# Mixer stage of a two-layer kernel: rows centred before the projection, evictions shared with ScalarE, tree sums, and five products per tile added on VectorE

## The chip, the core and the metric

The kernel runs on one core of one Trainium2 chip, as one program. The metric is the device time of the program in microseconds (us), lower is better. Three timed runs of the kernel before gave 3177.76, 3185.28 and 3185.59 us; the median is 3185.28 us.

## What is computed

The reference is a two-layer network on 8 x 512 tokens of 256 channels. Layer 0 is a selective state-space block followed by a mixture of experts; layer 1 is the "mixer" that this change edits, followed by a second mixture of experts. Cut to layer 1's mixer:

```python
Tl, Bs, Dm = query.shape                    # 8 positions, 512 sequences, 256 channels
qkv = query @ Wqkv.T + bqkv
q, k, v = jnp.split(qkv, 3, axis=-1)        # 16 heads of 16 channels each
...
Xc = X - X.mean(-1, keepdims=True)          # q, k centred over the 8 positions
Yc = Y - Y.mean(-1, keepdims=True)
c = jnp.einsum('bhiT,bhjT->bhij', Xc, Yc)   # 16x16 per head, summed over 8 positions
sx = (Xc * Xc).sum(-1, keepdims=True)
sy = (Yc * Yc).sum(-1)[..., None, :]
corr = jnp.clip(c / jnp.sqrt(sx * sy), 0.0, 1.0)
corr = jax.nn.softmax(corr, axis=-2)
attn = jnp.einsum('bhtd,bhde->bhte', vh, corr)
out = attn.transpose(2, 0, 1, 3).reshape(Tl * Bs, Dm) @ Wout.T + bout
```

Before it stand a gated residual and a layer norm, behind it another gated residual, a layer norm, and the router's logits.

## The kernel before

`program` runs eight stages one after the other, with a barrier between them: `setup`, `mamba`, `route` and `experts` of layer 0, `mixer`, `route` and `experts` of layer 1, `last`. Only `mixer` (line 1101) is touched. In the profile it lies between 1771 and 2560 us.

`mixer` works on four tiles of 128 sequences (one sequence per partition) by 8 positions. `rounds` (L1169) is a software pipeline: round `s` does the attention of tile `s`, the entry of tile `s + 1` (`nxt`) and the output of tile `s - 1` (`prv`). A prologue, which has only the entry of tile 0, comes first, and an epilogue, which has only the output of tile 3, last. Every engine has its own `body` whose order is written out by hand; the engines meet on semaphores alone.

**The attention of a tile** is 32 products. Products 0 to 15 (`pair`, L1385) are q times k: for one half of the heads and one position, a 128x2048 block of all channel pairs, on VectorE. Products 16 to 31 (L1390) are v times the softmax numerator. Each goes into one of four buffers `prod`, and TensorE adds it into PSUM by four matmuls with the identity (`add`, L1509), called a group here. A product waits until the group that last read its buffer, four products back, is done (L1380). Products 0 to 7 fill banks 0 to 3, 8 to 15 banks 4 to 7, 16 to 31 banks 0 to 3. `clip` (L1394) takes each half of the correlations out of PSUM, ScalarE does the `exp` (L1269), and product 16 waits for both. `softmax_sums` (L1398) is one strided reduction over i, `attention` (L1409) divides by it when all groups are in.

**The entry of the next tile**: `combine`, `gate_rows`, `add_rows` and a layer norm; TensorE transposes the rows (`turn_entry`), ScalarE evicts them into `hT` with the modulation (L1259), TensorE projects them to q, k, v, one position at a time, in `qkv` (L1490, banks 4/5 and 6/7 in turn), VectorE evicts q and k with their bias (L1351) and v with its bias (L1352) in `qkv_rows`. Then come `centre` (L1358 a strided reduction over the 8 positions, L1360 the subtraction), the squares on ScalarE (L1291), `lengths` (L1365, a strided reduction), a logarithm and an exponential on ScalarE (L1294, L1296), and `scale_qk` (L1369).

**The order.** VectorE's `body` (L1447) loops over n = 0 to 35, does product n, and then the steps whose place is n. The table that sets it is

```python
entry += [(21 + t // 2, lambda b, t=t: qkv_rows(b, t)) for t in range(TQ)] + [(26, centre), (29, lengths), (31, scale_qk)]
own = [(12, lambda b: clip(b, 0)), (15, lambda b: clip(b, 1)), (17, softmax_sums), (18, softmax_inverse), (NPR + 1, attention)]
```

TensorE's `body` (L1540) puts `turn_entry` before group 18 and two positions of `qkv` before each of the groups 19 to 22, the layer norm's transposes of the tile before ahead of group 13 and its logits ahead of group 15, and `output` (transposes and output projection, L1537) behind group 31. Groups go in the order of the products; a group that waits holds up all that stands behind it on TensorE.

## Time and profile before

| what | value |
|---|---|
| median of 3 timed runs | 3185.28 us (3177.76 to 3185.59) |
| the profiled execution | 3186.91 us, its span 3184.8 us, 2.1 us around it |
| mean granted TensorE clock | 0.916 of full |
| busy over the whole span | TensorE 83%, VectorE 75%, ScalarE 47%, GpSimd 33% |
| `mixer` in the span | about 1771 to 2560 us |

A share of busy time over the whole span says little about one stage, since the stages have different limits. The stretch of the mixer has to be read by itself: windows for who is busy, a timeline for who waits. In the order of time, its rounds begin at 1869.2, 2026.6, 2197.9 and 2371.5 us, with product 0 of the tile. A row of a timeline names the instruction's start, its length, and in brackets how long the engine was idle before it and who ended that. TensorE's matmuls of 32-bit numbers leave two records each, so one group of four matmuls is x8 in a row.

### The profile page before, as it was taken

How to read it: one execution, taken by the hardware profiler on the slowest of the kernel's cores; microseconds unless marked ns; L12 is line 12 of the kernel's file. 1: busy time of each engine (PE TensorE's matmuls, PEld its weight loads, DVE VectorE, ACT ScalarE, POOL GpSimd, SP SyncE). 2: the span in 40 equal slices, each digit the busy share in tenths (PEclk: the TensorE clock that was granted, in tenths of full speed). 3: DMA queues.
4: the chain of work that ended last, by engine and by line, in shares of the span. 5: the costliest groups of instructions: out<-in, count | busy, mean ns of one | idle time of the engine just before them, and what ended most of it. 6: DMA issues, size and time to landing. Idle time of an engine off the chain costs nothing. (4 is left out here: it accounts for less than half of the span.)

```text
span 3184.8 us, 36282 instructions
## 1 busy us (share of the span) xinstructions
PE 2639.6 (83%) x12216; PEld 1742.4 (55%) x12216; DVE 2397.0 (75%) x2227; ACT 1512.7 (47%) x2276; POOL 1050.1 (33%) x625
## 2 busy tenths in 40 slices
PE   5889899898988664799999459989898659999970
PEld 2334344343433222799999324444444349999970
DVE  1399999999999996677777277979777566777754
ACT  1554554555554431588888212222311117888850
POOL 0155556655565663322221330221000032222226
PEclk8999999999999986799999779999899859999995
DMA  3145555454555541576676500020101026776646
GB/s 108 54 133 146 133 150 158 130 152 126 156 136 145 151 129 50 183 242 237 228 233 218 177 27 27 28 65 27 40 0 40 13 91 212 239 238 230 233 156 190
DMA packets 285784, 432.33 MB, mean 136 GB/s; under 512 B 28592, under 2 KB 186544, under 8 KB 285696
## 3 DMA queue, kind: packets, MB, share of 16 engines
q1 hardware_dynamic: 250848, 373.60, 39.0%
q0 software_dynamic: 13632, 37.24, 3.4%
q10 hardware_dynamic: 21216, 20.45, 1.8%
q8 instruction: 39, 0.64, 0.1%
q14 instruction: 49, 0.40, 0.0%
HBM read 385.02 MB, written 46.20 MB: 135 GB/s over the span
## 5 line engine op out<-in xcount | busy, mean ns | idle before, releaser
L552 POOL TENSOR_TENSOR mam_w<-mam_w,mam_bc 128x1024 f32<-128x1024 f32 x256 | 601.6, 2350 | 578.2 <-DVE mam_wp L463 578.2
L469 DVE TENSOR_TENSOR_SCAN mam_w<-mam_dA,mam_wp 128x1024 f32<-128x1024 f32 x256 | 585.5, 2287 | 41.0 <-ACT mam_dA L361 11.0
L581 PE MATMUL mam_yacc<-mam_w,keep_ident 128*128 128x512 f32 x1024 | 510.6, 624 | 110.0 <-POOL mam_w L552 108.9
L1509 PE MATMUL mix_bank<-mix_prod,keep_ident 128*128 128x512 f32 x1024 | 470.2, 618 | 75.9 <-DVE mix_prod L1390 40.5
L1042 PE MATMUL ex_hp<-ex_xTs,ex_w1s 128*128 128x256 f32 x3744 | 462.2, 283 | 11.2 <-issue 7.8
L1042 PEld LDWEIGHTS ex_hp<-ex_xTs,ex_w1s 128*128 128x128 f32 x3744 | 454.3, 191 | 12.4 <-issue 8.2
L1042 PE MATMUL ex_yp<-ex_w2s,ex_hids 128*128 128x256 f32 x3744 | 459.3, 282 | 0.7 <-DVE ex_w2s L1002 0.7
L1042 PEld LDWEIGHTS ex_yp<-ex_w2s,ex_hids 128*128 128x128 f32 x3744 | 445.4, 189 | 1.1 <-DVE ex_w2s L1002 1.1
L932 POOL DMA_INDIRECT ex_xin<-s_h,keep_source x156 | 195.6, 1254 | 676.3 <-PE ex_tp L1052 646.8
L581 PEld LDWEIGHTS mam_yacc<-mam_w,keep_ident 128*128 128x128 f32 x1024 | 191.0, 196 | 387.8 <-POOL mam_w L552 194.7
L361 ACT ACTIVATE mam_dA<-mam_delta,mam_a_neg 128x511 f32<-128x511 f32 x512 | 332.5, 711 | 142.3 <-DVE mam_w L469 138.4
L1509 PEld LDWEIGHTS mix_bank<-mix_prod,keep_ident 128*128 128x128 f32 x1024 | 201.2, 199 | 329.3 <-issue 254.4
L463 DVE TENSOR_TENSOR mam_wp<-mam_du,mam_bc 128x1024 f32<-128x1024 f32 x256 | 331.5, 1295 | 19.9 <-issue 2.2
L971 ACT ACTIVATE ex_hid<-ex_hp,ex_b 128x256 f32<-128x256 f32 x624 | 257.9, 464 | 153.5 <-PE ex_hp L1042 153.5
L1022 DVE TENSOR_TENSOR ex_hids<-ex_hid,ex_hids 128x512 fp32r<-128x512 f32 x312 | 208.6, 689 | 113.1 <-ACT ex_hids L977 113.1
L998 DVE TENSOR_TENSOR ex_w1s<-ex_w,ex_w1s 128x2048 fp32r<-128x2048 f32 x78 | 178.8, 2293 | 102.8 <-ACT ex_w1s L946 102.8
L623 PE MATMUL mam_fb<-mam_xs,mam_w_conv 128*128 128x512 f32 x512 | 238.7, 592 | 3.5 <-ACT mam_raw L367 3.5
L1002 DVE TENSOR_TENSOR ex_w2s<-ex_w,ex_w2s 128x2048 fp32r<-128x2048 f32 x78 | 178.8, 2292 | 77.9 <-ACT ex_w2s L950 77.9
L1097 POOL DMA_INDIRECT mix_y<-s_ybuf,keep_get x64 | 106.7, 1668 | 392.7 <-DVE mix_xn L1327 329.4
L977 ACT ACTIVATE ex_hids<-ex_hid 128x512 fp32r<-128x512 f32 x312 | 197.4, 633 | 14.3
L946 ACT ACTIVATE ex_w1s<-ex_w 128x2048 fp32r<-128x2048 f32 x78 | 148.2, 1900 | 90.2 <-DMA ex_b<-in_b 90.2
L725 POOL TENSOR_SCALAR rt_tile_id<-keep_iota,rt_tile 128x78 fp32r<-128x78 f32 x64 | 43.2, 686 | 389.9 <-DVE rt_tile L827 389.9
(224 smaller groups left out, 2789.0 us busy)
## 6 DMA issues: line engine op xcount, KB each, us to landing
ex_w<-in_w SPq DMA_DIRECT2D x156, 1024.0 KB, 6.1
mam_bc<-s_bc SPq DMA_DIRECT2D x256, 512.0 KB, 4.8
s_ybuf<-ex_y ACTq DMA_DIRECT2D x78, 256.0 KB, 3.9
ex_b<-in_b SPq DMA_DIRECT2D x78, 128.0 KB, 5.8
mam_x<-in_x SPq DMA_DIRECT2D x8, 512.0 KB, 6.5
mam_xres<-in_x SPq DMA_DIRECT2D x8, 512.0 KB, 7.3
mam_rep<-s_modrow SPq DMA_DIRECT2D x8, 512.0 KB, 8.0
s_x<-mam_x SPq DMA_DIRECT2D x8, 512.0 KB, 5.7
```

Source lines behind the costliest of these rows:

```text
L361: ins = nc.scalar.activation(dA[q % 4][:, m, 1:], delta[par][:, m0 + m, 1:], ACT.Exp, scale=a_neg[:, m0 + m, n:n + 1])
L463: nc.vector.tensor_tensor(wp[:, :, :], du[par][:, m0:m0 + 2, :], bn, ALU.mult).then_inc(bu_ok.sem, 1)
L469: nc.vector.tensor_tensor_scan(w[q % 4][:, :, :].rearrange("p m t -> p (m t)"), dA[q % 4][:, :, :].rearrange("p m t -> p (m t)"), wp[:, :, ...
L552: nc.gpsimd.tensor_tensor(w[q % 4][:, :, :], w[q % 4][:, :, :], cn, ALU.mult).then_inc(hc_ok.sem, 1)
L581: ins = nc.tensor.matmul(yacc[:, m, :], ident[:, :], w[q % 4][:, m, :], start=False, stop=(q % NS == NS - 1))
L623: ins = nc.tensor.matmul(bank[kind, i][0:rows, :], todo[n][0], todo[n][1], start=(n == 0), stop=(n == len(todo) - 1))
L932: pool.indirect_dma_start(xin[t % 2][:, s, :], None, io[f"h{ly}"], bass.IndirectOffsetOnAxis(ap=keep["source"][:, c:c + 1], axis=0)).then_ ...
L971: ins = nc.scalar.activation(hid[par][:, 2 * i + m, :], hp[i][:, m, :], ACT.Gelu, bias=b1[par][:, 2 * i + m:2 * i + m + 1])
L977: nc.scalar.activation(hids[par][:, HI, 2 * i:2 * i + 2, :], hid[par][:, 2 * i:2 * i + 2, :], ACT.Copy).then_inc(h_hi.sem, 1)
L1022: V.tensor_tensor(hids[par][:, LO, 2 * i:2 * i + 2, :], hid[par][:, 2 * i:2 * i + 2, :], hids[par][:, HI, 2 * i:2 * i + 2, :].bitcast(F32) ...
L1042: mm = nc.tensor.matmul(out, a(i), b(j), start=(n == 0), stop=(n == 3 * len(terms) - 1))
L1509: mm = nc.tensor.matmul(bank[:, b0 + i, :], ident[:, :], prod[n % 4][:, 512 * i:512 * (i + 1)], start=a, stop=z)
```

## The change

Five edits, all in `mixer`:

- **Centring moves ahead of the projection.** `centre` sums `hT` over the 8 positions by three additions, and writes `hT` less the mean into a new tile `hTc`; q and k are projected from `hTc`, v from `hT`. The bias of q and k is left out, since it cancels in the centring. In VectorE's table `centre` goes from place 26 to 20, and TensorE's `qkv` waits for it.
- **q and k are evicted by ScalarE** (eight copies of 128x512); VectorE evicts v alone. `qkv` on TensorE starts one group later, ahead of groups 20 to 23, and `qkv_rows` one place later.
- **`lengths` becomes three additions, `softmax_sums` four**, each waiting for the one before; the softmax tree is kept in `squares`, so the squares wait for it.
- **Five pairs of products are added on VectorE**: 10 with 11, 18 with 19, 21 with 22, 24 with 25, 27 with 28. TensorE has 27 groups per tile in place of 32. A product whose buffer was last used by the first of a pair waits for the pair's sum in place of a group.

```diff
+        PAIRED = (10, 18, 21, 24, 27)
+        SUMS = NPR - len(PAIRED)
...
+                    if s is not None:
+                        act.wait_ge(prod_ok.sem, prod_ok.at(s, sums(NPC - 1)))
+                    for t in range(TQ):
+                        act.wait_ge(qkv_mm.sem, qkv_mm.at(nxt, t + 1))
+                        nc.scalar.activation(qk[:, t, :], bank[:, 4 + 2 * (t % 2), :], ACT.Copy).then_inc(qk_ok.sem, 1)
...
+            def centre(s):
+                dve.wait_ge(hT_ok["entry"].sem, hT_ok["entry"].at(s))
+                V.tensor_tensor(hTc[:, :, 0:4, :], hT[:, :, 0:4, :], hT[:, :, 4:8, :], ALU.add).then_inc(msum.sem, 1)
...
+                V.tensor_tensor(hTc[:, :, 4:6, :], hTc[:, :, 0:2, :], hTc[:, :, 2:4, :], ALU.add).then_inc(msum.sem, 1)
...
+                V.tensor_tensor(mean[:, :, :], hTc[:, :, 4, :], hTc[:, :, 5, :], ALU.add).then_inc(msum.sem, 1)
...
+                for k in range(KD):
+                    ins = V.scalar_tensor_tensor(hTc[:, k, :, :], mean[:, k, :].unsqueeze(1).to_broadcast([P, TQ, P]), -1.0 / TQ, hT[:, k, :, :],
+                                                 ALU.mult, ALU.add)
...
-                V.tensor_tensor(qk[:, t, :], both[:, 0:2 * D], b_qkv[:, 0:2 * D], ALU.add)
...
-                V.tensor_reduce(rs[:, :, :].rearrange("p a d -> p (a d)"), squares[:, :, :].rearrange("p t c -> p c t"), AX.X, ALU.add).then_inc(sqs.sem, 1)
+                V.tensor_tensor(squares[:, 0:4, :], squares[:, 0:4, :], squares[:, 4:8, :], ALU.add).then_inc(sqs.sem, 1)
...
+                if n - 1 in PAIRED:
+                    dve.wait_ge(part_ok.sem, part_ok.at(s, 2 * pairs_to(n - 1)))
+                    V.tensor_tensor(prod[n % 4][:, :], prod[n % 4][:, :], prod[(n - 1) % 4][:, :], ALU.add).then_inc(prod_ok.sem, 1)
...
-                entry += [(21 + t // 2, lambda b, t=t: qkv_rows(b, t)) for t in range(TQ)] + [(26, centre), (29, lengths), (31, scale_qk)]
+                entry += [(20, centre)] + [(22 + t // 2, lambda b, t=t: qkv_rows(b, t)) for t in range(TQ)] + [(29, lengths), (31, scale_qk)]
...
+                    pe.wait_ge(centred.sem, centred.at(s))
...
-                    if 19 <= n < 19 + TQ // 2 and nxt is not None:
+                    if 20 <= n < 20 + TQ // 2 and nxt is not None:
```

The order on TensorE in round 0, from product 0's group to the first positions of the next tile's projection. Before (x4 is one group; `mix_xn` are the entry's transposes):

```order
L1509 MATMUL mix_bank<-mix_prod,keep_ident 128x512 x72
L1471 MATMUL mix_bank<-keep_ident,mix_xn 128x128 x16
L1509 MATMUL mix_bank<-mix_prod,keep_ident 128x512 x4
L1490 MATMUL mix_bank<-mix_w_qkv,mix_hT 128x512 x2
L1490 MATMUL mix_bank<-mix_w_qkv,mix_hT 128x256 x2
L1490 MATMUL mix_bank<-mix_w_qkv,mix_hT 128x512 x2
L1490 MATMUL mix_bank<-mix_w_qkv,mix_hT 128x256 x2
L1509 MATMUL mix_bank<-mix_prod,keep_ident 128x512 x4
L1490 MATMUL mix_bank<-mix_w_qkv,mix_hT 128x512 x2
```

And in the change:

```order
L1554 MATMUL mix_bank<-mix_prod,keep_ident 128x512 x68
L1511 MATMUL mix_bank<-keep_ident,mix_xn 128x128 x16
L1554 MATMUL mix_bank<-mix_prod,keep_ident 128x512 x4
L1532 MATMUL mix_bank<-mix_w_qkv,mix_hTc 128x512 x2
L1532 MATMUL mix_bank<-mix_w_qkv,mix_hT 128x256 x2
L1532 MATMUL mix_bank<-mix_w_qkv,mix_hTc 128x512 x2
L1532 MATMUL mix_bank<-mix_w_qkv,mix_hT 128x256 x2
L1554 MATMUL mix_bank<-mix_prod,keep_ident 128x512 x4
L1532 MATMUL mix_bank<-mix_w_qkv,mix_hTc 128x512 x2
```

Group 10 is gone from the first row, and the group between the transposes and the projection is now that of the sum of products 18 and 19, where it was that of product 18 alone.

The order on VectorE in the same round, from product 19 (before: the first of the row of three) to the first evictions. Before:

```order
L1390 TENSOR_TENSOR mix_prod<-mix_v,mix_corr 128x2048 x3
L1351 TENSOR_TENSOR mix_qk<-mix_bank,mix_b_qkv 128x512
L1352 TENSOR_TENSOR mix_v_next<-mix_bank,mix_b_qkv 128x256
L1351 TENSOR_TENSOR mix_qk<-mix_bank,mix_b_qkv 128x512
L1352 TENSOR_TENSOR mix_v_next<-mix_bank,mix_b_qkv 128x256
```

And in the change:

```order
L1421 TENSOR_TENSOR mix_prod<-mix_v,mix_corr 128x2048
L1424 TENSOR_TENSOR mix_prod<-mix_prod 128x2048
L1421 TENSOR_TENSOR mix_prod<-mix_v,mix_corr 128x2048
L1366 TENSOR_TENSOR mix_hTc<-mix_hT 128x2x512
L1368 TENSOR_TENSOR mix_hTc<-mix_hTc 128x2x256
L1370 TENSOR_TENSOR mix_mean<-mix_hTc 128x256
L1373 SCALAR_TENSOR_TENSOR mix_hTc<-mix_mean,mix_hT 128x1024 x2
L1421 TENSOR_TENSOR mix_prod<-mix_v,mix_corr 128x2048 x2
L1424 TENSOR_TENSOR mix_prod<-mix_prod 128x2048
L1383 TENSOR_TENSOR mix_v_next<-mix_bank,mix_b_qkv 128x256 x2
```

Between product 19 and the first eviction there now stand two sums of products and the five instructions of the centring, which TensorE's projection waits for.

## Rows read from the trace of the kernel before

**Rows 1.** Windows, by stage: us, busy PE, PEld, DVE, ACT, POOL, clock, DMA.

```profile
1805.30:1869.20 63.90, 25.96 (x80) 15.98 (x80) 31.09 (x20) 20.57 (x34) 0.00 (x0) 0.71 0.26 92
1934.00:2026.60 92.60, 83.01 (x208) 39.54 (x208) 77.15 (x39) 18.99 (x31) 0.00 (x0) 0.94 0.04 12
2026.60:2106.00 79.40, 72.84 (x224) 39.47 (x224) 65.71 (x65) 21.66 (x35) 38.68 (x16) 0.96 0.26 80
2106.00:2197.90 91.90, 82.51 (x208) 39.46 (x208) 77.16 (x39) 18.87 (x30) 0.00 (x0) 0.94 0.04 12
2279.00:2371.50 92.50, 82.93 (x208) 39.52 (x208) 77.20 (x40) 18.92 (x30) 0.00 (x0) 0.94 0.00 0
2371.50:2450.60 79.10, 74.02 (x224) 40.36 (x224) 54.52 (x40) 15.31 (x22) 0.00 (x0) 0.94 0.13 40
2450.60:2513.00 62.40, 58.06 (x128) 25.01 (x128) 44.39 (x18) 0.00 (x0) 0.00 (x0) 0.95 0.00 0
```

**Rows 2.** Timeline of TensorE, round 1: start, length, instruction, idle before.

```profile
2039.43 44.80 PE L1509 MATMUL mix_bank<-mix_prod,keep_ident 128*128 128x512 f32 x104
...
2094.44 3.63 PE L1522 MATMUL mix_bank<-mix_w_gate,mix_hT 128*128 128x8 f32 x32
...
2108.35 9.46 PE L1509 MATMUL mix_bank<-mix_prod,keep_ident 128*128 128x512 f32 x16 [6.74 <-DVE mix_prod L1390]
2117.65 1.91 PE L1471 MATMUL mix_bank<-keep_ident,mix_xn 128*128 128x128 f32 x16
...
2124.04 5.43 PE L1490 MATMUL mix_bank<-mix_w_qkv,mix_hT 128*128 128x512 f32 x16 [0.67 <-ACT mix_hT L1259]
2129.31 3.60 PE L1509 MATMUL mix_bank<-mix_prod,keep_ident 128*128 128x512 f32 x8
...
2174.83 12.09 PE L1509 MATMUL mix_bank<-mix_prod,keep_ident 128*128 128x512 f32 x24 [2.41 <-DVE mix_prod L1390]
```

**Rows 3.** Timeline of VectorE, round 1, round 3 and epilogue.

```profile
2072.76 2.28 DVE L1385 TENSOR_TENSOR mix_prod<-mix_qk 128x2048 f32<-128x2048 f32 x1
...
2094.24 2.29 DVE L1385 TENSOR_TENSOR mix_prod<-mix_qk 128x2048 f32<-128x2048 f32 x1
2101.65 2.29 DVE L1394 TENSOR_SCALAR mix_corr<-mix_bank 128x2048 f32<-128x2048 f32 x1 [5.12 <-PE mix_bank L1509]
...
2106.00 4.49 DVE L1390 TENSOR_TENSOR mix_prod<-mix_v,mix_corr 128x2048 f32<-128x2048 f32 x2 [1.86 <-ACT mix_corr L1269]
...
2135.52 0.69 DVE L1351 TENSOR_TENSOR mix_qk<-mix_bank,mix_b_qkv 128x512 f32<-128x512 f32 x1 [2.79 <-PE mix_bank L1490]
...
2446.35 2.29 DVE L1394 TENSOR_SCALAR mix_corr<-mix_bank 128x2048 f32<-128x2048 f32 x1 [17.46 <-PE mix_bank L1509]
...
2528.91 2.29 DVE L1422 TENSOR_TENSOR mix_att<-mix_att,mix_rep 128x2048 f32<-128x2048 f32 x1
2531.23 2.29 DVE L1427 TENSOR_TENSOR mix_xi<-mix_xi,mix_att 128x2048 f32<-128x2048 f32 x1
```

**Rows 4.** Groups of instructions by line and shape, 1800 to 2560 us.

```profile
L1358 DVE TENSOR_REDUCE mix_mean<-mix_qk 128x512 f32<-128x4096 f32 x4 | 28.6, 7143 | 0.0
L1398 DVE TENSOR_REDUCE mix_rz<-mix_corr 128x256 f32<-128x4096 f32 x4 | 28.1, 7014 | 0.0
...
L1351 DVE TENSOR_TENSOR mix_qk<-mix_bank,mix_b_qkv 128x512 f32<-128x512 f32 x32 | 22.1, 691 | 69.0 <-PE mix_bank L1490 69.0
...
L1263 ACT ACTIVATE mix_hT<-mix_bank 128x512 f32<-128x512 f32 x32 | 18.0, 600 | 99.8 <-PE mix_bank L1471 99.8
...
L1360 DVE SCALAR_TENSOR_TENSOR mix_qk<-mix_mean,mix_qk 128x4096 f32<-128x4096 f32 x4 | 17.7, 4426 | 0.1
...
L1352 DVE TENSOR_TENSOR mix_v_next<-mix_bank,mix_b_qkv 128x256 f32<-128x256 f32 x32 | 13.3, 414 | 0.0
```

**Rows 5.** Windows behind two idle gaps of TensorE; columns as in rows 1.

```profile
2174.80:2178.30 3.50, 3.47 (x5) 1.64 (x6) 3.50 (x2) 2.71 (x2) 0.00 (x0) 0.55 0.00 0
...
2281.40:2291.20 9.80, 9.80 (x16) 4.19 (x17) 9.80 (x3) 1.46 (x3) 0.00 (x0) 0.71 0.00 0
```

More of the change, by code:

```diff
@@ L1176, in rounds, with sums, pairs_to @@
             body(None, None, NST - 1)
+        def sums(n):
+            return n + 1 - len([p for p in PAIRED if p <= n])
+        def pairs_to(n):
+            return len([p for p in PAIRED if p <= n])
         def later(s):
@@ L1379, in pair @@
                 if n >= 4:
-                    dve.wait_ge(acc_ok.sem, acc_ok.at(s, n - 3))
+                    if n - 4 in PAIRED:
+                        dve.wait_ge(prod_ok.sem, prod_ok.at(s, sums(n - 3)))
+                    else:
+                        dve.wait_ge(acc_ok.sem, acc_ok.at(s, sums(n - 4)))
+                alone = n not in PAIRED and n - 1 not in PAIRED
+                done = prod_ok if alone else part_ok
                 if n < NPC:
@@ L1397, in softmax_sums @@
             def softmax_sums(s):
-                V.tensor_reduce(rz[:, :, :], corr[:, :, :, :].rearrange("p h i j -> p h j i"), AX.X, ALU.add).then_inc(zs_ok.sem, 1)
+                tree = squares[:, 0:4, :].rearrange("p t c -> p (t c)").rearrange("p (h i j) -> p h i j", h=HEADS, i=8)
+                V.tensor_tensor(tree, corr[:, :, 0:8, :], corr[:, :, 8:16, :], ALU.add).then_inc(zs_ok.sem, 1)
+                for n, m in enumerate((4, 2)):
+                    dve.wait_ge(zs_ok.sem, zs_ok.at(s, n + 1))
+                    V.tensor_tensor(tree[:, :, 0:m, :], tree[:, :, 0:m, :], tree[:, :, m:2 * m, :], ALU.add).then_inc(zs_ok.sem, 1)
+                dve.wait_ge(zs_ok.sem, zs_ok.at(s, 3))
+                V.tensor_tensor(rz[:, :, :], tree[:, :, 0, :], tree[:, :, 1, :], ALU.add).then_inc(zs_ok.sem, 1)
             def softmax_inverse(s):
```

56 lines of the change are left out of this document (33 added, 23 removed).

## Prediction

> **What bounds the kernel now.** I read the windows by stage first [rows 1], then the two timelines, then the groups by shape for prices. The edits touch the mixer alone, 789 of 3185 us, and there neither engine is the bound by itself. A round has two halves: products 0 to 15 until the correlations are clipped, and products 16 to 31 until `attention`. In the second half of round 1 TensorE is busy 82.5 and VectorE 77.2 of 91.9 us, rounds 0 and 2 read alike (92.6 and 92.5), so each waits for the other in turn [rows 1]. VectorE waits 2.79 us for a projected position (three such waits in the half) [rows 3]; TensorE waits 6.74 us for product 16 at the head of the half and 2.41 us for product 27 [rows 2]. In the first half groups run without a gap from 2039.43 for 44.8 us, thirteen of them at 3.45 us [rows 2]. Round 3 has no next tile: VectorE waits 17.46 us for TensorE ahead of the second clip [rows 3], and TensorE is busy 58.1 of 62.4 us in the half behind [rows 1]. In the prologue TensorE is busy 26 of 63.9 us: one chain without cover [rows 1].
>
> **Prices.** A product is 2.2 us when it follows another freely (two in 4.49) and 2.32 behind one that it needs (2528.91 to 2531.23) [rows 3]; the sum of a pair, which reads both, costs 2.3. A 1024-wide addition stands in no row that I use; 512 takes 0.69 and 2048 takes 2.29 [rows 3, 4], which bound it, and a straight line between gives 1.22. I take that, since the 256-wide one of 0.41 lies on the same line [rows 4]; all the 1024-wide ones together, five a round, make 2.6 us less at the one end and 5 us more at the other. So:
> - `centre`: a strided reduction 7.14 and a subtraction 4.43 [rows 4] become 1.22 + 0.69 + 0.41 and two quarters of the subtraction (2.4), with joints 4.8 us: 6.8 less.
> - q and k evictions: 8 starts of 0.6 (0.69 less the overlap) leave VectorE: 4.8 less. On ScalarE a 128x512 copy out of PSUM takes 0.60 [rows 4], and it is busy 18.9 of 91.9 us [rows 1]. Behind these copies in its queue stand only the squares, the two table functions and the copy of v, and nobody needs v before product 31 is done, so they cost nothing; uncovered they would cost 8 x 0.6. A position's banks come free by its copy and by VectorE's eviction of v; the next position, 2.6 us on TensorE, covers both. The squares wait for the softmax tree, which is done 40 us before them. No DMA is added or moved, and SyncE's and GpSimd's queues stand as they did.
> - `lengths`: the shape of `centre`'s reduction, 7.1 to 4.3: 2.8 less. `softmax_sums`: 7.0 to 4.7: 2.3 less.
> - Five sums of products: 11.5 more on VectorE; five groups, 17.2 us, less on TensorE.
>
> Per full round VectorE loses 5.2 us of work and TensorE 17.2. How much becomes time is a walk through each half.
>
> **Second half, rounds 0 to 2** (product 16 at 0; round 1's clock times less 2106.0). Groups 16 and 17 end at 11.8 and the transposes at 13.6, as before [rows 2], and `hT` is ready at 18.0, since the projection, which waited for it, started at 2124.04 [rows 2]. VectorE: products 16, 17, the tree, 18, reciprocal (1.7), 19 with its sum to 17.5, 20, then `centre` from 19.6 to 24.4, so it does not wait for `hT`. TensorE does the group of 18+19 from 17.5 to 21 and then waits for `centre`: the projection starts at 24.4, where it started at 18.0. From there TensorE is the limit: two positions take 5.2 us, a group 3.45 [rows 2]; with groups 20, 22 and 23 among them (21 is gone) the eight positions end at 52 and group 23 at 55.4. VectorE waits 3.8, 2.2, 3.2 and 0.9 us on the way, then does 27, 28 with its sum, 29 (to 64.5), `lengths` (to 68.7), 30, 31 (to 73.1) and `scale_qk` (to 77.5). TensorE's groups 30 and 31 run from 71.0 to 77.9. `attention` starts at 78, the next product 0 at 80.2, before at 91.9.
>
> The walk opens two gaps on TensorE, 4.0 us ahead of the group of 18+19 and 3.4 ahead of the projection. Behind the gap of 2.41 us a stretch of 3.5 us had a granted clock of 0.55 of full (2.4 GHz), so it ran almost wholly at the lower level, 1.2 GHz [rows 2, 5], and half of it, 1.75 us, is lost behind a gap. The first loss lies under the wait for `centre`, the second is on the path, perhaps: I take 1.3. With rounds 0 and 2 a little longer than round 1 the gain is 10.8 us each, **32.4 for three**. Bounds: 8 (both losses twice) to 12.4.
>
> **First half, rounds 1 and 2.** Here VectorE is nearly as late as TensorE: product 15 starts at 2094.24, the logits hold TensorE from 2094.44 for 3.63, and group 15 ends at 2101.65, where the clip starts [rows 2, 3]. Now product 11 (2072.76) is followed by its sum, ready at 2077.4, but group 9 ends at 2039.43 + 10 x 3.45 = 2073.9: TensorE idles 3.5 us in place of doing group 10, and all of VectorE behind it is 2.3 later. Product 14 is ready at 2093.2, group 14 ends at 2096.6, logits 2100.2, group 15 2103.7. So **2.1 slower, twice**; bounds 0 and 4, by the same clock loss. The half gives the removed group back. In round 0 TensorE had no logits and no gap; the sums fall out to 0 there.
>
> **Round 3.** First half: VectorE has 17.46 us to spare, so one group less counts in full: 3.4 (bounds 1.7 and 3.4). Second half: VectorE has no centring to do and four sums more; products come later than groups, the last four groups run from 44.3 to 58.0 and `attention` starts at 58.1 in place of 62.4: 4.3, less 0.9 for gaps of 2 to 5.6 us. Together **6.8**.
>
> **Prologue.** The chain loses the old `centre` (11.6), gains the new one ahead of the projection (4.8), loses 2.8 in `lengths` and 0.5 at the last eviction; 0.9 off for the clock, which has longer to fall before the projection: **9.0**, bounds 7 and 10.
>
> **Sum.** 32.4 - 4.2 + 0 + 6.8 + 9.0 = 44.0 us. Stages behind the mixer start earlier and are otherwise the same. From the profiled execution's 3186.9 us that is 3142.9; it was 1.6 above the median of the three runs, so I say 3141.3.
>
> **Rivals.**
> - *VectorE is the bound alone.* For: it is busy 77 of 91.9 and its waits shrink. Then a full round gains its 5.2 us and no idle time, and round 3's second half nothing: 15.6 + 9.0 + 3.4 = 28, 3157. Against: 14.7 us of its time in a second half was waiting for TensorE, at a projection that now has three groups among its positions in place of four.
> - *TensorE is the bound throughout.* Four rounds of 17.2 and the prologue: 78, 3107. Against: in the first half of round 1 product 15 was ready at 2096.5, only 1.5 us before TensorE came to it [rows 2, 3].
> - *The clock falls and stays down.* Nine gaps over 2.4 us are new: one in the first half and two in the second of rounds 1 and 2, two in round 0, one in round 3. The rows show losses of 1.75 us (3.5 at 0.55) and 2.8 (9.8 at 0.71) behind a gap [rows 5]; nine of the longer are 25 us, of which some 5 are in my sum already: 3161. It turns to slower if the clock stays at half from the projection's start through most of its run: 31 us of dense matmuls in three rounds would lose 31 each, 93 against 44: 3234. The point that decides is 44/3 = 14.7 lost per round, so 29 us of work that take twice as long. Against: behind each gap that the rows show, dense matmuls bring the level back within 10 us. The Trainium skill, "TensorE: Matmul & The Clock Gate", section "Why this matters for your kernels", asks for no idle gaps between bursts of matmuls, since the clock goes back to its lower level after them; this change opens such gaps on purpose. By that rule the loss comes once per gap; the trace agrees on the fall, with 0.55 behind 2.41 us.
> - *The sums buy nothing.* If `centre` or the pair sums come so late that every group they save is idle time, only the prologue is left: 3176.
>
> **How the numbers follow.** My forecast, 3141, with its own range of 3129 to 3154 (all its bounds at once would be 27 to 55 us of gain, and they will not all fall one way): 0.68. VectorE alone, 3157: 0.14. TensorE throughout, 3107: 0.07. The clock down: 0.06, of it 0.04 slower. Nothing but the prologue: 0.05. The range of 8 in 10 takes in VectorE's case and the lower bounds: 3124 to 3161. A measurement of this kernel tells 0.3%, 10 us, from no change. Faster by more: 0.68 + 0.14 + 0.07 + 0.02 and a part of the last case, 0.92. Within: 0.04. Slower: 0.04.
>
> **What would show it.** The round from one product 0 to the next should be some 147 us (157 before) in round 0 and 163 (171 before) in round 1; the prologue's product 0 some 9 us earlier; group 15 of round 1 later against product 0 than before, by 2; a gap of about 3.5 us ahead of the group of 10+11 and ahead of the projection. The strided reductions of 7 us should be gone, with additions of 1.2 us in their place, and VectorE's 128x2048 rows five more per tile. I am wrong if VectorE waits nowhere in the second half, if the mean clock there is far under 0.94 [rows 1], or if the projection waits for ScalarE's evictions.

## The result and the profile after

The changed kernel takes **3133.64 us** (median of 4 runs, 3131.78 to 3135.80), beside 3185.44 us of the kernel before (4 runs, 3177.76 to 3187.05). The ratio is 0.9845, with a 95% interval of 0.9833 to 0.9857: faster by 1.55%. The profiled execution took 3133.72 us, its span 3131.5 us, at a mean granted clock of 0.917 (0.916 before). So 53.2 us lie between the two profiled executions; the mixer alone went from 789.8 to 736.3 us, 53.5 less.

The stages, cut at the same instructions in both traces (product 0 and product 16 of each round):

| stage | before, us | after, us | change | forecast |
|---|---|---|---|---|
| gather | 34.2 | 34.3 | +0.1 | 0 |
| prologue | 64.1 | 55.0 | -9.1 | -9.0 |
| first halves, rounds 0 to 3 | 64.8, 79.4, 81.1, 79.2 | 64.3, 82.3, 80.6, 73.5 | -0.5, +2.9, -0.5, -5.7 | 0, +2.1, +2.1, -3.4 |
| second halves, rounds 0 to 2 | 92.6, 91.9, 92.4 | 80.6, 80.6, 80.6 | -12.0, -11.3, -11.8 | -10.8 each |
| second half, round 3 | 62.4 | 58.4 | -4.0 | -3.4 |
| epilogue | 47.6 | 46.2 | -1.4 | 0 |

Windows by stage of the changed kernel, which answer to [rows 1] (us, busy PE, PEld, DVE, ACT, POOL, clock, DMA; in order the prologue, the second half of round 0, the halves of round 1, the second half of round 2, the halves of round 3):

```profile
1805.70:1860.70 55.00, 26.59 (x80) 16.29 (x80) 16.88 (x18) 25.34 (x42) 0.00 (x0) 0.75 0.31 108
1925.00:2005.60 80.60, 69.00 (x176) 33.34 (x176) 69.15 (x44) 23.73 (x38) 0.00 (x0) 0.94 0.05 13
2005.60:2087.90 82.30, 70.36 (x216) 37.28 (x216) 67.98 (x67) 21.47 (x35) 31.13 (x16) 0.95 0.25 77
2087.90:2168.50 80.60, 69.54 (x176) 33.47 (x176) 69.15 (x44) 23.60 (x38) 0.00 (x0) 0.93 0.04 13
2249.10:2329.70 80.60, 69.18 (x176) 33.34 (x176) 69.15 (x44) 23.55 (x38) 0.00 (x0) 0.94 0.00 0
2329.70:2403.20 73.50, 67.91 (x216) 36.56 (x216) 56.81 (x42) 15.07 (x22) 0.00 (x0) 0.98 0.14 43
2403.20:2461.60 58.40, 46.35 (x96) 19.38 (x96) 50.67 (x26) 0.00 (x0) 0.00 (x0) 0.88 0.00 0
```

In a second half TensorE is now busy 69.5 and VectorE 69.2 of 80.6 us. Before it was 82.5 and 77.2 of 91.9. They are level, and each is still idle for some 11 us. TensorE's timeline of round 1, which answers to [rows 2]:

```profile
2008.61 7.17 PE L1583 MATMUL mix_bank<-mix_w_o,mix_hT 128*128 128x256 f32 x32 [0.84 <-ACT mix_hT L1273]
2015.62 34.50 PE L1554 MATMUL mix_bank<-mix_prod,keep_ident 128*128 128x512 f32 x80
2053.61 3.70 PE L1554 MATMUL mix_bank<-mix_prod,keep_ident 128*128 128x512 f32 x8 [3.50 <-DVE mix_prod L1424]
...
2072.95 4.32 PE L1567 MATMUL mix_bank<-mix_w_gate,mix_hT 128*128 128x8 f32 x32
2077.12 6.36 PE L1554 MATMUL mix_bank<-mix_prod,keep_ident 128*128 128x512 f32 x8
2090.22 10.08 PE L1554 MATMUL mix_bank<-mix_prod,keep_ident 128*128 128x512 f32 x16 [6.74 <-DVE mix_prod L1421]
2100.14 1.91 PE L1511 MATMUL mix_bank<-keep_ident,mix_xn 128*128 128x128 f32 x16
2105.41 5.40 PE L1554 MATMUL mix_bank<-mix_prod,keep_ident 128*128 128x512 f32 x8 [3.36 <-DVE mix_prod L1424]
2112.41 1.95 PE L1532 MATMUL mix_bank<-mix_w_qkv,mix_hTc 128*128 128x512 f32 x4 [1.61 <-DVE mix_hTc L1373]
...
2139.99 17.64 PE L1554 MATMUL mix_bank<-mix_prod,keep_ident 128*128 128x512 f32 x40
2159.09 7.13 PE L1554 MATMUL mix_bank<-mix_prod,keep_ident 128*128 128x512 f32 x16 [1.46 <-DVE mix_prod L1421]
```

The new gaps stand where they were forecast: 3.50 us ahead of the group of 10+11, 3.36 ahead of that of 18+19 (4.0 forecast), and one ahead of the projection, of 1.61 us where 3.4 was forecast. Round 2 has the first of them too, and there the two groups behind it ran slowly, where in round 1 the group behind it took 3.70:

```profile
2216.42 10.13 PE L1554 MATMUL mix_bank<-mix_prod,keep_ident 128*128 128x512 f32 x16 [3.49 <-DVE mix_prod L1424]
```

VectorE's timeline of round 1, and one row of round 3, which answer to [rows 3]:

```profile
2051.26 2.29 DVE L1424 TENSOR_TENSOR mix_prod<-mix_prod 128x2048 f32<-128x2048 f32 x1
...
2083.52 2.29 DVE L1428 TENSOR_SCALAR mix_corr<-mix_bank 128x2048 f32<-128x2048 f32 x1 [8.49 <-PE mix_bank L1554]
...
2107.47 1.22 DVE L1366 TENSOR_TENSOR mix_hTc<-mix_hT 128x1024 f32<-128x1024 f32 x1
2109.91 2.36 DVE L1373 SCALAR_TENSOR_TENSOR mix_hTc<-mix_mean,mix_hT 128x1024 f32<-128x1024 f32 x2
2123.86 0.42 DVE L1383 TENSOR_TENSOR mix_v_next<-mix_bank,mix_b_qkv 128x256 f32<-128x256 f32 x1 [2.00 <-PE mix_bank L1532]
2166.27 2.29 DVE L1449 TENSOR_TENSOR mix_att<-mix_bank,mix_rz 128x2048 f32<-128x2048 f32 x1 [0.69 <-PE mix_bank L1554]
...
2398.89 2.29 DVE L1428 TENSOR_SCALAR mix_corr<-mix_bank 128x2048 f32<-128x2048 f32 x1 [12.29 <-PE mix_bank L1554]
```

`attention` waits 0.69 us for the last group, as it did in rounds 0 to 2 of the kernel before: in both kernels the two engines reach the end of the half almost together. Groups by line and shape, the rows that stand in the place of [rows 4]:

```profile
L1424 DVE TENSOR_TENSOR mix_prod<-mix_prod 128x2048 f32<-128x2048 f32 x20 | 45.8, 2292 | 0.7
L1304 ACT ACTIVATE mix_qk<-mix_bank 128x512 f32<-128x512 f32 x32 | 19.1, 597 | 113.5 <-PE mix_bank L1532 113.5
...
L1389 DVE TENSOR_TENSOR mix_squares<-mix_squares 128x1024 f32<-128x1024 f32 x4 | 4.9, 1224 | 0.1
```

A 1024-wide addition takes 1.22 us, which was an estimate before, and twenty sums of products take 2.29 each.

### The profile page after: what moved, and what is told of

Its sections match the earlier page's. It is cut to its first block and busy times, and to the rows that moved or that the text cites. A ratio compares the mean times of both kernels' runs of the same rounds, so it can differ in the third digit from the quotient of the medians.

```text
span 3131.5 us, 36075 instructions
## 1 busy us (share of the span) xinstructions
PE 2572.0 (82%) x12056; PEld 1707.0 (55%) x12056; DVE 2373.4 (76%) x2247; ACT 1529.8 (49%) x2308; POOL 1041.9 (33%) x625
## 5 line engine op out<-in xcount | busy, mean ns | idle before, releaser
L1554 PE MATMUL mix_bank<-mix_prod,keep_ident 128*128 128x512 f32 x864 | 409.1, 631 | 83.6 <-DVE mix_prod L1421 31.3
L1554 PEld LDWEIGHTS mix_bank<-mix_prod,keep_ident 128*128 128x128 f32 x864 | 171.9, 202 | 307.1 <-issue 216.5
L1097 POOL DMA_INDIRECT mix_y<-s_ybuf,keep_get x64 | 98.9, 1545 | 369.2 <-DVE mix_xn L1344 305.7
L623 PEld LDWEIGHTS mam_fb<-mam_xs,mam_w_conv 128*128 128x128 f32 x512 | 96.7, 189 | 127.5 <-issue 127.5
```

Source lines behind the costliest of these rows:

```text
L623: ins = nc.tensor.matmul(bank[kind, i][0:rows, :], todo[n][0], todo[n][1], start=(n == 0), stop=(n == len(todo) - 1))
L1554: mm = nc.tensor.matmul(bank[:, b0 + i, :], ident[:, :], prod[n % 4][:, 512 * i:512 * (i + 1)], start=a, stop=z)
```

## The experiments

The theory from the prediction: in a second half TensorE and VectorE limit each other in turn, so an edit that relieves one of them shows only as far as the other can follow. Its rivals are that one engine is the bound alone. To tell them apart, the edits are taken in all combinations of three: **P**, the five pairs; **T**, sums over rows by additions; **C**, the centring ahead of the projection. The kernels ran in three groups, each with its own runs of the kernel before: 3180.11, 3180.45 and 3180.41 us.

**Pairs alone (P), the run pairs_only.** The kernel before, with the pairs and what waits on them:

```diff
+        PAIRED = (10, 18, 21, 24, 27)
+        SUMS = NPR - len(PAIRED)
...
+                if n - 1 in PAIRED:
+                    dve.wait_ge(part_ok.sem, part_ok.at(s, 2 * pairs_to(n - 1)))
+                    V.tensor_tensor(prod[n % 4][:, :], prod[n % 4][:, :], prod[(n - 1) % 4][:, :], ALU.add).then_inc(prod_ok.sem, 1)
...
+                if n in PAIRED:
+                    return
```

> The kernel before with the five sums of product pairs alone; centring, evictions and reductions stay as they were. Theory (two engines that meet; TensorE's saving counts only where TensorE is late): in a second half with a next tile VectorE still has the old reductions, so it is late, and its 9 us of extra sums eat the idle time that TensorE's shorter queue opens: about 91.8 us from product 16 to the next product 0, as before. First halves 0, +2, +2 and -3.4, the last second half 2 less. Total within 4 us of 3185. Rival VectorE alone decides: 5 x 2.3 us in four rounds more, 3231. Rival TensorE alone decides: 5 x 3.45 us in four rounds less, 3116.

Measured: 3187.41 us, ratio 1.0022 (1.0012 to 1.0031). TensorE loses 17 us of work per full round, and the kernel is slower, by 7 us against its own runs of the kernel before. The second halves took 94.4 to 95.1 us, where I had expected some 91.8: in round 1 VectorE is busy 86.1 of 95.1 us (77.2 of 91.9 before), so of 8.9 us more work 5.7 went into its waits and 3.2 show. TensorE's timeline in round 1 shows why:

```profile
2157.87 13.90 PE L1528 MATMUL mix_bank<-mix_prod,keep_ident 128*128 128x512 f32 x32
2184.13 10.04 PE L1528 MATMUL mix_bank<-mix_prod,keep_ident 128*128 128x512 f32 x16 [12.36 <-DVE mix_prod L1407]
```

and VectorE's of the same kernel what it does meanwhile:

```profile
2165.74 7.14 DVE L1367 TENSOR_REDUCE mix_mean<-mix_qk 128x512 f32<-128x4096 f32 x1
2172.92 4.42 DVE L1369 SCALAR_TENSOR_TENSOR mix_qk<-mix_mean,mix_qk 128x4096 f32<-128x4096 f32 x1
```

TensorE has run dry by 2171.8 and waits 12.36 us behind the old centring. The time that the pairs save there is idle time.

**All but the pairs (T and C), the run no_pairs.** The changed kernel with one line:

```diff
-        PAIRED = (10, 18, 21, 24, 27)
+        PAIRED = ()
```

> The changed kernel with no pair summed: 32 groups a tile again, all other edits stay. Theory: in a second half with a next tile TensorE is late throughout the projection, groups 30 and 31 end at about 85 us and the next product 0 is at 87 where it is at 80.6 in the changed kernel: 6.6 us more in three rounds, 2 more in round 3's second half, first halves even out. Total about 3157, so that pairs alone and the rest alone add up to half of the whole gain. Rival VectorE alone: 46 us less, 3088. Rival TensorE alone: 69 us more, 3202.

Measured: 3155.52 us, ratio 0.9925 (0.9908 to 0.9943), as expected. Here TensorE is the late one; its row behind the projection of round 1, and VectorE's wait for the end of it:

```profile
2144.83 31.06 PE L1554 MATMUL mix_bank<-mix_prod,keep_ident 128*128 128x512 f32 x72
```

```profile
2175.93 2.29 DVE L1449 TENSOR_TENSOR mix_att<-mix_bank,mix_rz 128x2048 f32<-128x2048 f32 x1 [5.38 <-PE mix_bank L1554]
```

Nine groups follow each other without a gap, and VectorE, done with everything else, waits 5.38 us.

**The reductions back (P and C), the run no_trees.** `lengths` and `softmax_sums` of the changed kernel as one strided reduction each:

```diff
-                V.tensor_tensor(squares[:, 0:4, :], squares[:, 0:4, :], squares[:, 4:8, :], ALU.add).then_inc(sqs.sem, 1)
...
+                V.tensor_reduce(rs[:, :, :].rearrange("p a d -> p (a d)"), squares[:, :, :].rearrange("p t c -> p c t"), AX.X, ALU.add).then_inc(sqs.sem, 1)
...
+                V.tensor_reduce(rz[:, :, :], corr[:, :, :, :].rearrange("p h i j -> p h j i"), AX.X, ALU.add).then_inc(zs_ok.sem, 1)
```

> The changed kernel with lengths and softmax_sums as strided reductions again (7.1 and 7.0 us in place of 4.3 and 4.7). Theory: softmax_sums stands ahead of the centring, which the projection waits for, so its 2.3 us shift the whole second half; lengths stands between TensorE's last groups and product 30, where VectorE is late, so its 2.8 us count too: 5.1 us in three rounds, 2.8 in the prologue, 2.3 in round 3: about 3154. Rival TensorE alone decides: only the prologue counts, 3137.

Measured: 3161.84 us, ratio 0.994 (0.9922 to 0.9958), 8 us more than expected: 28 us lost, where VectorE's 5.1 us a round make 20. TensorE's end of round 1 has the rest:

```profile
2150.98 17.64 PE L1544 MATMUL mix_bank<-mix_prod,keep_ident 128*128 128x512 f32 x40
2172.94 10.02 PE L1544 MATMUL mix_bank<-mix_prod,keep_ident 128*128 128x512 f32 x16 [4.32 <-DVE mix_prod L1417]
2185.35 3.46 PE L1501 MATMUL mix_bank<-keep_ident,mix_att 128*128 128x128 f32 x16 [2.38 <-DVE mix_att L1439]
```

The longer reduction opens a gap of 4.32 us (1.46 in the changed kernel), and the two groups behind it take 10.02 us in place of 7.13: the price of the work and, behind the gap, 2.9 us of clock (1.5 and 3.0 in rounds 0 and 2).

**The centring back behind the projection (P and T), the run centre_behind.** In the changed kernel, as three additions and one subtraction on the evicted q and k:

```diff
-                entry += [(20, centre)] + [(22 + t // 2, lambda b, t=t: qkv_rows(b, t)) for t in range(TQ)] + [(29, lengths), (31, scale_qk)]
+                entry += [(22 + t // 2, lambda b, t=t: qkv_rows(b, t)) for t in range(TQ)] + [(26, centre)] + [(29, lengths), (31, scale_qk)]
...
-                    pe.wait_ge(centred.sem, centred.at(s))
...
-                for rows, c0, c1, bk in ((hTc, 0, 512, 4 + 2 * (t % 2)), (hT, 512, W3, 5 + 2 * (t % 2))):
+                for rows, c0, c1, bk in ((hT, 0, 512, 4 + 2 * (t % 2)), (hT, 512, W3, 5 + 2 * (t % 2))):
```

> The changed kernel with its centring put back behind the projection, on the evicted q and k (three tree additions and one 128x4096 subtraction, some 8.7 us of VectorE at place 26), the projection reading the rows as they are, q's and k's squares waiting for it; tree sums, ScalarE's evictions and all five pairs stay. It tells what the order of centring and projection is worth by itself. My walk of the two engines through the second half: VectorE carries 4.0 us more per tile than with the centring at 20 (8.7 against 4.7), TensorE starts the projection 1.6 us earlier, and the second half of a round comes out 1.2 us longer; the prologue 4 us longer. Expected: second halves of rounds 0 to 2 at 82, prologue 59, in all 3141 us (3137 to 3147). Rival, VectorE alone sets the second half, so that all 4.0 us show in each of them: 3149 us. Rival, the place of the centring is what made the pairs pay (they alone gave nothing in the kernel before): second halves near 92, 3170 us or more.

Measured: 3150.84 us, ratio 0.9909 (0.9887 to 0.9932); second halves 86.9, 86.7 and 86.7, prologue 58.3. My walk's 82 was wrong, and the first rival, VectorE's 4.0 us in full, is still short by 2.2 us a half. The trace has both parts. TensorE, in round 0:

```profile
1978.99 10.46 PE L1549 MATMUL mix_bank<-mix_prod,keep_ident 128*128 128x512 f32 x24
1997.25 16.09 PE L1549 MATMUL mix_bank<-mix_prod,keep_ident 128*128 128x512 f32 x32 [7.79 <-DVE mix_prod L1420]
```

It runs dry and waits 7.79 us behind the centring, so VectorE sets the end. And VectorE's waits for TensorE between the first projected position and `centre` add up to 12.3 us, where the same stretch of the changed kernel has 10.3. The centring used to lie ahead of the projection; with it gone from there VectorE comes to the projection's waits sooner, waits 2.0 us more, and does the longer work behind them: 4.0 + 2.0 of the 6.2.

**Centring alone (C) and additions alone (T), the runs centre_alone and trees_alone.** The kernel with the reductions, and that with the centring behind, each with `PAIRED = ()` as above. In the first the mean is by additions too, since it needs them where it now stands.

> The kernel before with the centring ahead of the projection (tree additions for the mean) and ScalarE's evictions, and nothing else: no pairs, both sums over rows by one strided reduction of VectorE each. With the run trees_alone it parts the gain of the run no_pairs (3155.5 us) into its two parts. Theory: without pairs TensorE is late from the projection to the end of the second half, so the reduction at the end hides under its backlog and only the one of the softmax counts, which puts the centring and with it the projection 2.3 us later: second halves 90 to 91 (no_pairs 87.6 to 89.2), prologue 58, 3165 us (3159 to 3170). Rival, the reductions cost nothing without pairs: 3157.

> The kernel before with tree additions in place of its strided reductions (mean, squared lengths, softmax) and ScalarE's evictions, and nothing else: the centring stays behind the projection, no pairs. Theory: without pairs TensorE sets the second half, and VectorE's 4 us more for the centring of q and k hide under TensorE's backlog; the projection need not wait for the centring (2.6 us in the run no_pairs). Second halves 85 to 87, prologue 58, 3150 us (3145 to 3157): the place of the centring then gains nothing but the prologue's 3 us while there are no pairs. Rival, the place is what gained: second halves of 90 and more, 3165 us or more.

Measured: 3166.42 us for centring alone, ratio 0.9957 (0.994 to 0.9973), second halves 90.4 to 90.5; 3154.74 us for additions alone, ratio 0.9917 (0.99 to 0.9933), second halves 85.2 to 85.8. Both as expected.

All eight together; the gain is the ratio's, in per cent of the kernel before, with intervals of about 0.1 to 0.2 either way. The table is no clean cross. The evictions are on VectorE in the first two rows and on ScalarE in the others, and in the others the projection also stands one group later on TensorE, a place that no run has by itself; a part of what the third and fourth row gain can be theirs. The additions for the mean come with T or with C, and C is more than a place: VectorE's centring takes 8.65 us behind the projection and 4.71 ahead of it.

| P | T | C | us | gain, % | second halves, us |
|---|---|---|---|---|---|
| | | | 3180 to 3185 | 0 | 91.9 to 92.6 |
| x | | | 3187.41 | -0.22 | 94.4 to 95.1 |
| | | x | 3166.42 | 0.43 | 90.4 to 90.5 |
| | x | | 3154.74 | 0.83 | 85.2 to 85.8 |
| x | | x | 3161.84 | 0.60 | 87.2 to 88.7 |
| x | x | | 3150.84 | 0.91 | 86.7 to 86.9 |
| | x | x | 3155.52 | 0.75 | 87.6 to 89.2 |
| x | x | x | 3133.64 | 1.55 | 80.6 |

The pairs are worth -0.22, 0.17 and 0.08 points with neither or one of the others, and 0.80 with both. The centring ahead of the projection is worth nothing beside the additions (0.83 without it, 0.75 with it) until the pairs come, and then 0.64. Additions gain most by themselves, 0.83. The three alone sum to 1.04; together they give 1.55. That is two engines that hold each other: VectorE has to be relieved (T, C) before relieving TensorE (P) shows, and the other way round. Either rival in which one engine is the bound alone would let the edits simply add.

A part of it is the clock. In a second half of rounds 0 to 2 TensorE has the same work in the four kernels with pairs, and it is busy 69.0 to 69.5 us in the changed kernel, but 70.3 to 72.3 with P alone, 70.7 to 70.9 with P and T, and 71.4 to 72.5 with P and C, where it waits longer in between. If all of that became time, it would be at most 8.5 us in the three halves, 0.27 points. The pairs gain 0.6 to 1.0 points more with both other edits than with one of them or neither, so the waits are the larger part.

**q and k evicted by VectorE, the run vector_evicts.** The changed kernel with the copies moved back, without the bias, so that VectorE has 8 starts of 0.69 us more:

```diff
-                    for t in range(TQ):
-                        act.wait_ge(qkv_mm.sem, qkv_mm.at(nxt, t + 1))
-                        nc.scalar.activation(qk[:, t, :], bank[:, 4 + 2 * (t % 2), :], ACT.Copy).then_inc(qk_ok.sem, 1)
...
+                V.tensor_scalar(qk[:, t, :], bank[:, 4 + 2 * (t % 2), :], 1.0, None, ALU.mult).then_inc(qk_ok.sem, 1)
```

> The changed kernel with q and k evicted by VectorE (a 128x512 copy per position ahead of v's). Theory: VectorE waits for TensorE at the evictions anyhow, 3.8, 2.2 and 3.2 us, so 8 x 0.6 us go into its waits and only about 1 us shows, at the last eviction of the prologue: 3135. Rival VectorE alone decides: 4.8 us in three rounds and 0.6 in the prologue, 3149.

Measured: 3134.01 us, ratio 0.9852 (0.9834 to 0.9871), second halves 80.6 each: no difference, though VectorE is busy 73.9 us of them in place of 69.2. VectorE's timeline, where the changed kernel's row of 2123.86 waited 2.00 us:

```profile
2123.55 0.69 DVE L1380 TENSOR_SCALAR mix_qk<-mix_bank 128x512 f32<-128x512 f32 x1 [0.81 <-PE mix_bank L1530]
```

The copies fill time in which VectorE waited for the projection anyway. So the 4.8 us per round that this edit takes off VectorE are worth nothing as the rest stands.

**Is the fall of the clock behind a gap a cost? The run gap_filled.** Behind the gap of 3.36 us the group of 18+19 takes 5.40 us in place of some 3.5, under a wait. Four matmuls of zeros (they change no sum) fill the gap:

```diff
+                        if s is not None:
+                            for i in range(4):
+                                nc.tensor.matmul(bank[:, i, :], ident[:, :], zero[:, :], start=False, stop=False)
```

> The changed kernel with four matmuls of zeros (128x512, added into the sums that are open) on TensorE behind the entry's transposes, where it waits 3.4 us for the pair of products 18 and 19; nothing else is changed, and the zeros change no sum. They take 3.4 us at full clock. My reading is that the gap costs nothing itself: group 19 runs at half clock behind it (5.40 us in place of 3.43), but the projection behind it waits for the centring on VectorE anyway. Expected: group 19 in about 3.5 to 3.7 us, a wait ahead of the projection of 3 us in place of 1.6, second halves of rounds 0 to 2 within 0.5 us of 80.6, and 3133 us in all (3130 to 3136). Rival, the clock's fall behind the gap is on the path: 2 us less in each of three second halves, 3127 us. Other rival, the zeros delay group 19 and all behind it: 3.4 us more in each, 3144 us.

Measured: 3145.49 us, ratio 0.9884 (0.9867 to 0.99): slower than the changed kernel by some 12 us, with second halves of 82.3 and first halves of 65.6, 85.1, 85.0 and 78.0. None of the three expectations held: the total lies near the second rival's 3144, but the second halves are 1.7 us longer each, not 3.4, and the larger part came in the first halves. TensorE in round 0, and windows (columns as above) of this kernel:

```profile
1936.47 3.60 PE L1598 MATMUL mix_bank<-mix_zero,keep_ident 128*128 128x512 f32 x8
1941.46 3.70 PE L1556 MATMUL mix_bank<-mix_prod,keep_ident 128*128 128x512 f32 x8 [1.39 <-DVE mix_prod L1426]
1948.46 2.53 PE L1534 MATMUL mix_bank<-mix_w_qkv,mix_hTc 128*128 128x512 f32 x4 [3.31 <-DVE mix_hTc L1375]
1950.79 1.91 PE L1534 MATMUL mix_bank<-mix_w_qkv,mix_hT 128*128 128x256 f32 x4
```

```profile
1941.40:1945.20 3.80, 3.70 (x8) 1.44 (x8) 3.77 (x4) 0.00 (x0) 0.00 (x0) 1.00 0.00 0
1948.40:1954.70 6.30, 6.24 (x13) 3.45 (x14) 6.27 (x3) 0.60 (x1) 0.00 (x0) 0.73 0.00 0
2006.00:2019.00 13.00, 11.87 (x48) 9.99 (x49) 9.90 (x7) 5.05 (x9) 6.72 (x4) 0.74 0.09 26
```

Group 19 kept its clock, and the wait behind it grew to 3.31 us, as I said. But then the fall came at the projection (0.73), which is on the path, and again at the output of round 1 (0.74; transposes and output took 2.44 and 9.62 us, where the changed kernel has 1.94 and 7.17). Rounds 2 and 3 have the same slow output (9.57 and 9.52 us), and group 15 took 6.60 to 6.64 us in rounds 1 to 3, where the changed kernel has 6.36, 5.38 and 5.04. The fall was moved, not removed. Why filling this gap slows the output some 70 us behind it, no run shows. The Trainium skill, "TensorE: Matmul & The Clock Gate", section "Why this matters for your kernels", advises against idle gaps between bursts of matmuls. The trace agrees that the clock falls behind such a gap: it fell behind the 3.31 us that the zeros left ahead of the projection. Closing one gap while leaving the wait behind it cost 0.4% here; behind the gap that was closed, the slow stretch had lain under a wait.

**Without pair 10, the run no_pair_10.** Products 10 and 11 go to TensorE apart again:

```diff
-        PAIRED = (10, 18, 21, 24, 27)
+        PAIRED = (18, 21, 24, 27)
```

> The changed kernel with products 10 and 11 going to TensorE apart; the other four pairs stay. My reading is that the first half of a round is bound by TensorE's adding only until group 15 and that the pair there costs VectorE 2.3 us for a group of 3.4 us that TensorE has time for: against the run without any pairs the first halves of rounds 1 and 2 were 5.7 and 2.6 us longer with the pair, and that of round 3 was 4.3 us shorter. Expected: those three numbers again, 3130 us (3126 to 3134), first halves of rounds 1 and 2 at 77 and 78 us, of round 3 at 78. Rival, pair 10 pays its way as TensorE's busy time says (3.4 us less in each of four rounds): 3145 us or more without it.

Measured: 3125.31 us (3121.62 to 3128.27), ratio 0.982 (0.9803 to 0.9836), a little better than expected: first halves 64.0, 76.6, 76.5 and 76.4, second halves 80.6 as before. TensorE in round 1:

```profile
2014.67 44.80 PE L1554 MATMUL mix_bank<-mix_prod,keep_ident 128*128 128x512 f32 x104
...
2069.68 3.63 PE L1567 MATMUL mix_bank<-mix_w_gate,mix_hT 128*128 128x8 f32 x32
2073.17 3.68 PE L1554 MATMUL mix_bank<-mix_prod,keep_ident 128*128 128x512 f32 x8
```

Thirteen groups without a gap, as in [rows 2], and no slow group 15 (3.68, where the pair leaves 6.36). The pair costs 5.7 and 4.1 us in rounds 1 and 2 and gains 2.9 in round 3. The intervals of this ratio and the changed kernel's just touch (0.9836 and 0.9833), so that the pair costs time is shown by these halves more than by the total.

**Two versions meant to beat both, the runs even_pace and output_first.** The first paces the projection: one piece every second place, pairs 21, 23, 25 and 27 in between, ScalarE evicts v too, and VectorE adds v's bias for all rows at once.

```diff
-        PAIRED = (10, 18, 21, 24, 27)
+        PAIRED = (21, 23, 25, 27)
...
+                entry += [(20, centre)] + [(30, lengths), (31, v_bias), (31, scale_qk)]
...
-                    if 20 <= n < 20 + TQ // 2 and nxt is not None:
+                    if n in (20, 22, 24, 26) and nxt is not None:
```

> A version meant to beat both kernels: pairs 21, 23, 25, 27 in place of 10, 18, 21, 24, 27; the projection's four pieces one every second place (ahead of the groups at 20, 22, 24, 26, of which none waits for two products made in a row behind it); ScalarE evicts v too, and VectorE adds v's bias for all eight rows at once at place 31; the lengths a place later. TensorE's and VectorE's work in a second half is nearly equal in the changed kernel (gaps of 3.4, 1.6, 1.5 and 2.4 us on TensorE), and the eight small additions of v stop VectorE for 2 us each four times, since they wait for the projection. My walk of both engines gives a second half of 75 us in place of 80.6. Expected: 3114 us (3108 to 3124), no wait of VectorE for the projection left, second halves of rounds 0 to 2 at 75. Rival, ScalarE's longer evictions (two per row) hold up the projection's banks, as each row's banks must be free two rows later: second halves at 80 to 82, 3130 us or more.

Measured: 3124.04 us (3122.35 to 3128.03), ratio 0.9824 (0.9807 to 0.984), 10 us above the expected 3114. The second halves came as walked, 75.3, 75.7 and 76.7, but the first halves were 81.1, 79.3 and 80.0 in rounds 1 to 3, which I had not walked. TensorE at the seam:

```profile
1999.68 3.22 PE L1510 MATMUL mix_bank<-keep_ident,mix_att 128*128 128x128 f32 x16 [3.87 <-DVE mix_att L1448]
2003.59 7.17 PE L1579 MATMUL mix_bank<-mix_w_o,mix_hT 128*128 128x256 f32 x32 [0.69 <-ACT mix_hT L1273]
```

TensorE has finished and waits for `attention`, which stands behind the scaling of q and k on VectorE. So the second version puts it ahead (against even_pace):

```diff
-                entry += [(20, centre)] + [(30, lengths), (31, v_bias), (31, scale_qk)]
+                entry += [(20, centre)] + [(30, lengths), (31, v_bias), (NPR + 1, scale_qk)]
```

> The run even_pace with one step moved: VectorE makes the attention (the last sums times the inverse of the softmax's sums) before it scales the next tile's q and k, not behind it. In even_pace TensorE waits 3.87 us for the attention, since the scaling of 4.42 us stands ahead of it, and its transposes and the output behind that gap run slower. Product 0 of the next tile needs both, so it starts no later. Theory: TensorE bounds the first half until group 15, so the output's earlier start is worth its 3.9 us and some of the clock in each of rounds 1 to 3: first halves near 76 in place of 81.1, 79.3 and 80.0, and 3112 us in all (3107 to 3118). Rival, the first half waits for VectorE's products as much as for TensorE: 3121 to 3126, first halves within 2 us of even_pace's.

Measured: 3122.6 us (3119.96 to 3124.31), ratio 0.9814 (0.9797 to 0.983), where I expected 3112. The first halves did fall, to 76.9, 76.9 and 73.4, but the second halves rose to 79.9, 80.1 and 80.1. VectorE:

```profile
1998.83 2.29 DVE L1448 TENSOR_TENSOR mix_att<-mix_bank,mix_rz 128x2048 f32<-128x2048 f32 x1 [2.85 <-PE mix_bank L1551]
2001.04 4.42 DVE L1394 TENSOR_TENSOR mix_qk<-mix_qk,mix_rs 128x4096 f32<-128x4096 f32 x1
```

Now VectorE waits 2.85 us for the last group, with the scaling held up behind it. The gain of one half is given back in the other. The total lies in the range of the expectation's rival, but not by its reason, since the first halves moved by 2.4 to 6.6 us. This version and the two before it have lower medians than both kernels, and the interval of this one lies clear of the changed kernel's (0.9833 to 0.9857); among the three the intervals overlap, so which is best is open.

## Why the prediction was right

Forecast were 44.0 us off the mixer, at 3141.3 us; measured are 53.5 in the profiled mixer and 3133.64 us, inside the range. By its own steps:

- **The walk of the second half was right to half a microsecond.** With product 16 at 0 (2087.87), it put the group of 18+19 at 17.5 (measured 17.5), the projection at 24.4 (24.5), the last position's end at 52 (52.1), groups 30 and 31 from 71.0 (71.2), `attention` at 78 (78.4) and the next product 0 at 80.2 (80.6).
- **The 1.3 us taken off each of them for the clock was the wrong term.** The clock did fall behind the gap of 3.36 us, and the slow group (5.40 us) shrank the gap ahead of the projection from the 3.4 forecast to 1.61, behind which the projection ran at full clock. So of the two losses that the walk priced only the first came, and it lay under the wait for `centre`. Windows of the changed kernel, at the group and at the projection:

```profile
2105.40:2110.80 5.40, 5.39 (x8) 2.02 (x8) 5.30 (x5) 1.06 (x4) 0.00 (x0) 0.68 0.00 0
2112.40:2117.60 5.20, 5.19 (x16) 3.11 (x17) 5.17 (x3) 0.60 (x1) 0.00 (x0) 1.00 0.00 0
```

  Three second halves gave 35.1 us in place of 32.4.
- **The first halves of rounds 1 and 2 were right in mechanism, and near in size by luck.** The sum of 10+11 opened the gap of 3.5 us (3.50). Behind product 0, group 15 starts at 71.5 and 70.8 us in rounds 1 and 2; in the run without that pair it starts at 68.5 and 68.4, so the pair makes it 3.0 and 2.3 later, where the walk had 2.1. It also leaves group 15 slow, 6.36 and 5.38 us in place of 3.68, a loss that the forecast had only in its bounds. Against the kernel before, the clock then gave some of it back: in round 1 the output ran at full clock (7.17 us, 9.24 before; the transposes ahead of it 1.94, 2.81 before), so group 15 started only 0.2 us later than before (71.5 and 71.3), not the 2 that the prediction named as a sign, and ended 2.9 later, since it had taken 3.68 before. In round 2 group 15 was slow before as well, and about as much was won as lost. Forecast 4.2 slower together, measured 2.4: the difference is clock that the walk did not place.
- **Round 3's first half gave 5.7, not 3.4**: VectorE still waits 12.29 us at the second clip (17.46 in [rows 3]), so TensorE's time counts: the removed group, and 2.95 us for transposes and output at full clock, 1.96 and 7.17 us, where they were 2.88 and 9.20. The run vector_evicts, which has the same program there, took 75.2 us for this half in place of 73.5, so some of the gain is one execution's clock. Its second half gave 4.0 (3.4 forecast): `attention` came 58.4 us behind product 16, by the walk 58.1, and most of the 0.9 taken off for gaps did not show.
- **The prologue was right**, 9.1 for 9.0. The term for the clock, 0.9, was 0.8: the eight positions of the projection took 23.2 us from first to last, 22.4 before. The run with the centring behind puts 5.8 of it (64.1 to 58.3) on the additions and the evictions (the run vector_evicts has 55.1 there, so the evictions give none of it), and the other 3.3 on the centring ahead of the projection.
- **The evictions at no cost** was right; but the 4.8 us that they take off VectorE are worth nothing in the second halves.
- **Three slips in its working** change little. The prologue's terms add to 9.2, not 9.0. The upper bound of a second half is 12.1 by its own figures (92.3 on the mean, less 80.2), not 12.4. And in the rival of the clock, 14.7 us lost per round are 14.7 us of full-clock work that take 29, not 29 us that take twice as long.

The rounds from one product 0 to the next came out at 144.9 us (147 forecast) in round 0 and 162.9 (163) in round 1. Of the 9.5 us by which the mixer beat the forecast, the second halves of rounds 0 to 2 are 2.7, the first halves 4.6, round 3's second half 0.6, and the epilogue 1.4. The epilogue's instructions are the same, so that part is luck: over all the kernels here it took between 46.2 and 49.3 us, and the changed kernel's logits took 3.95 us where they took 6.99 before, its output 9.28 where it took 7.17. What the walk had right is the order of waits; most of what it missed is where the clock fell.

The rivals: VectorE alone falls by the run without pairs (TensorE late by 5.38 us), TensorE throughout by the run with pairs alone (TensorE idle for 12.36). The clock came back behind every gap that the rows show, so it did not stay down. That the sums buy nothing is true of them alone, and false with the other two edits.

## What to carry to other kernels

Where two engines wait for each other in turn, walk both through the stage with the places of their waits; the busy share names no bound, and edits are not worth a price each. Relieve both sides, and then try to leave out each edit: pair 10 and the evictions on ScalarE were worth nothing or less, in a change that gained 1.55%. When an edit shortens one stage, read the seam to the next before counting the gain.
